# A graph-network kernel whose operator is built from slot products: other layout, other interleaving

## What was changed

- The four slot products of a bank write 100 neighbouring columns each (before: 25 runs of four, 16 apart); the one-hots of the second ring are stored so that the columns of one window are 4 elements apart (before 16); ScalarE's copy does the reordering.
- One half lookup, one group or two of slot products and one block alternate; before, whole lookups, whole sets of four groups and one to three blocks.
- Masks and sums of the edge scores stand between rings of chunks 2 and 3; the gathers of attributes no longer wait for the stored scales; each chunk has its own tile of sums; two rings of the next chunk but one are made early.
- The prologue: 128 instead of 112 columns of weights in the start products, key transposes among those of the features, key copies on ScalarE, small loads ahead of the degree's round trip, the degree summed by three adds and a short reduction, four PSUM banks for transposes and first products.

```diff
...
+KEYS_AT = 9
+WIN_BLOCKS = 22
...
+        cmp_all = cut(adj32, 0, NGRP * NW // 2 + 8, f16)
...
-        mr = cut(adj32, 14384, 2 * CH * P, f16).rearrange("p (q r e) -> p q r e", r=WD, e=P)
+        mr = cut(adj32, 14384, 2 * CH * P, f16).rearrange("p (r q e) -> p r q e", r=WD, e=P)
...
-        oh_hi = [cut(adj32, 20896 + 400 * i, 400, f16).rearrange("p (e b) -> p e b", b=NB) for i in range(2)]
+        oh_hi = [cut(adj32, 20896 + 400 * i, 400, f16).rearrange("p (h b e) -> p h b e", h=2, b=NB) for i in range(2)]
...
+        esw = [cut(adj32, 28480 + 16 * i, 16) for i in range(CH)]
...
-        ring2 = [cut(adj32, at, 800, f16).rearrange("p (c s) -> p c s", s=BATCH) for at in (34064, 38224)]
+        ring2 = [cut(adj32, at, 800, f16).rearrange("p (i c u) -> p i c u", c=HC, u=4) for at in (34064, 38224)]
...
+            return bank(4 + (NP2 * l + p) % 4 if l else (4, 5, 0, 1)[p % 4])
...
+            return bank(7 - p % 4)
...
+        def groups(b, n):
+
+            return range(b * KEEPS // n, (b + 1) * KEEPS // n)
...
-                pool.wait_ge(dnv_stored, 48)
                 pool.wait_ge(att_stored, 32)
                 pool.wait_ge(att_parts, 32)
-                window(0)
-                window(1)
+                pool.wait_ge(h_lo, NP2)
+                window_att(0)
+                window_att(1)
+                pool.wait_ge(dnv_stored, 48)
+                window_dinv(0)
+                window_dinv(1)
...
+            for i, v in enumerate((mlp_b, bn_g, bn_b)):
+                sp.dma_start(fcol[:, i, :, :], v.rearrange("l (h p) -> p (l h)", p=P), allow_slow_non_contiguous=True).then_inc(fcol_in, 16)
+            sp.dma_start(ewt[:, :, 0, 3], ew1.rearrange("l k n -> n (l k)"), allow_slow_non_contiguous=True).then_inc(ewt_in, 16)
+            for l in range(LAYERS):
+                sp.dma_start(ewt[:, l, 1, 0:3], ew2[l].rearrange("k n -> n k"), allow_slow_non_contiguous=True).then_inc(ewt_in, 16)
...
-                keep(1)
                 es_out(2)
                 es_in_slot(2)
+                keep(1)
...
+            act.wait_ge(turned_k, 1)
+            A.activation(key_i[:, 0:4 * PA], bank(0)[:, 0:4 * PA], ACT.Copy)
+            A.activation(key_i[:, 4 * PA:NW], bank(1)[:, 0:3 * PA], ACT.Copy).then_inc(key_kept, 1)
...
-                        A.activation(slot(q)[:, :, at:at + KG], win_bank(n).rearrange("p (b n) -> p b n", n=KG),
-                                     ACT.Copy).then_inc(win_kept, 1)
+                        A.activation(slot(q)[:, :, at:at + KG].rearrange("p b (u d) -> p b u d", d=WD),
+                                     win_bank(n).rearrange("p (u b d) -> p b u d", u=4, d=WD), ACT.Copy).then_inc(win_kept, 1)
...
+            for n in (64, 32, 16):
+                link(V.tensor_tensor(mr[0:PA, :, :, 0:n], mr[0:PA, :, :, 0:n], mr[0:PA, :, :, n:2 * n], ALU.add))
+            link(V.tensor_reduce(deg4[0:PA, :, :].rearrange("p q r -> p r q"), mr[0:PA, :, :, 0:16], AX.X, ALU.add))
...
-                    for to, vals, n in ((ring1[m % 2], slom, P), (ring2[m % 2], key2, HC)):
-                        last = V.tensor_tensor(to, iot_rep[:, 0:n, :], vals[:, w0:w0 + BATCH].unsqueeze(1).broadcast_to((P, n, BATCH)),
-                                               ALU.is_equal)
-                    last.then_inc(ring_ready, 1)
+                    V.tensor_tensor(ring1[m % 2], iot_rep, slom[:, w0:w0 + BATCH].unsqueeze(1).broadcast_to((P, P, BATCH)), ALU.is_equal)
+                    V.tensor_tensor(ring2[m % 2], iot_rep[:, 0:HC, 0:4].unsqueeze(1).broadcast_to((P, 4, HC, 4)),
+                                    key2[:, w0:w0 + BATCH].rearrange("p (i u) -> p i u", u=4).unsqueeze(2).broadcast_to((P, 4, HC, 4)),
+                                    ALU.is_equal).then_inc(ring_ready, 1)
...
+                    step(V.tensor_tensor(oh_hi[j % 2], shi_h[:, j * PIECE:(j + 1) * PIECE].rearrange("p (h e) -> p h e", h=2).unsqueeze(2)
+                                         .broadcast_to((P, 2, NB, HALF)), iot_rep[:, 0:NB, :].unsqueeze(1).broadcast_to((P, 2, NB, HALF)),
+                                         ALU.is_equal))
...
+                dve.wait_ge(key_kept, 1)
+                V.tensor_scalar(fa_i, key_i, 2, 1023, ALU.logical_shift_right, ALU.bitwise_and)
+                V.tensor_scalar(hi_i, key_i, 19, None, ALU.logical_shift_right)
+                V.tensor_scalar(fb_i, key_i, WD - 1, None, ALU.bitwise_and)
+                step(V.tensor_scalar(lo_i, key_i, 12, P - 1, ALU.logical_shift_right, ALU.bitwise_and))
+                V.scalar_tensor_tensor(key2, hi_i, float(WD), fb_i, ALU.mult, ALU.add)
+                step(V.tensor_tensor(mask, fa_i, iot_i, ALU.not_equal))
+                step(V.scalar_tensor_tensor(slom, mask, float(P), lo_i, ALU.mult, ALU.add))
+                dve.sem_inc(fields_ready, 1)
                 for p in range(NP2):
+                    if p < NBAT:
+                        ring(0, p)
...
-                for k in range(NBAT):
-                    ring(2, k)
-                dve.wait_ge(bc_in, 16)
+                ring(2, 0)
+                ring(2, 1)
+                ring(2, 2)
                 es_mask(0)
+                ring(2, 3)
+                ring(2, 4)
                 es_sum(0)
                 es_mask(1)
+                ring(2, 5)
                 es_sum(1)
+                es_mask(2)
+                ring(2, 6)
+                ring(3, 0)
+                es_sum(2)
+                es_mask(3)
                 es_low(0)
+                dve.wait_ge(bc_in, 16)
                 es_low(1)
+                ring(3, 1)
                 scale_out(0)
                 chunk_stats(0, 0)
-                ring(3, 0)
-                es_mask(2)
                 scale_out(1)
                 chunk_stats(0, 1)
-                es_sum(2)
                 for q in range(3, CH):
-                    es_mask(q)
-                    ring(3, q - 2)
                     es_sum(q)
-                    if q == 4:
-                        es_low(2)
-                ring(3, 5)
+                    if q + 1 < CH:
+                        es_mask(q + 1)
+                    ring(3, q - 1)
                 ring(3, 6)
+                es_low(2)
                 es_low(3)
+                ring(4, 0)
+                ring(4, 1)
                 scale_out(2)
                 chunk_stats(0, 2)
                 for c in range(3, CH):
                     if c + 1 < CH:
...
-                        for k in range(NBAT):
+                        for k in range(2, NBAT):
                             ring(c + 1, k)
                         es_low(c + 1)
+                    if c + 2 < CH:
+                        ring(c + 2, 0)
+                        ring(c + 2, 1)
...
+                    at = g * NW + q * WQ
+                    last = T.matmul(bank(q)[:, 0:1], cmp_all[:, at:at + P], ones_h[:, 0:1], start=(g == 0), stop=(g == NGRP - 1))
...
-                def windows(q, k):
-
-                    m = q * NBAT + k
-                    pe.wait_ge(ring_ready, m + 1)
-                    for i in range(BATCH // 4):
-                        n = m * (BATCH // 4) + i
+                def windows(q, gs):
+
+                    for v in gs:
+                        n = q * KEEPS + v
+                        m, i = n // 4, n % 4
+                        if i == 0:
+                            pe.wait_ge(ring_ready, m + 1)
                         if n >= 2:
                             pe.wait_ge(win_kept, n - 1)
-                        to = win_bank(n).rearrange("p (b u d) -> p u b d", u=4, d=WD)
                         for u in range(4):
-                            w = 4 * i + u
-                            last = T.matmul(to[:, u, :, :], ring1[m % 2][:, :, w], ring2[m % 2][:, :, w], start=True, stop=True)
+                            last = T.matmul(win_bank(n)[:, u * HC:(u + 1) * HC], ring1[m % 2][:, :, 4 * i + u],
+                                            ring2[m % 2][:, i, :, u], start=True, stop=True)
                         last.then_inc(win_done, 1)
...
-                y_pair(0, 0)
-                y_pair(0, 1)
                 for p in range(NP2):
-                    if p < NBAT:
-                        windows(0, p)
-                    if p + 2 < NP2:
-                        y_pair(0, p + 2)
+                    y_pair(0, p)
+                    if 2 <= p < NBAT + 2:
+                        windows(0, range(4 * (p - 2), 4 * (p - 1)))
                 pe.wait_ge(win_kept, KEEPS)
                 pe.wait_ge(y_lo, NP2)
                 pe.wait_ge(ew_lo, 1)
-                for j in range(PIECES):
-                    select(j)
-                    if j % 2 == 0:
-                        windows(1, j // 2)
-                    if j < NP2 - 1:
-                        block(0, 2 * j, parts)
-                        block(0, 2 * j + 1, parts)
+                for n in range(2 * PIECES):
+                    select(n)
+                    windows(1, groups(n, 2 * PIECES))
```

(142 more changed lines are left out.)

17 lines of the change are left out of this document (2 added, 15 removed).

## The program it belongs to

```python
for l in range(5):
    edge_fea = concat([edge_attr[:, 3:] @ ew1[l], edge_attr[:, 0:3] @ ew2[l]], axis=-1)
    msg = norm[:, None] * (h[row] + edge_fea)
    agg = segment_sum(msg, col, num_segments=n)
    h = relu(concat([h, agg], axis=1) @ mlp_w[l] + mlp_b[l])
    h = (h - mean(h)) * rsqrt(var(h) + eps) * bn_g[l] + bn_b[l]
    if l != 4: h = relu(h)
x = layernorm(x + h)
x = layernorm(x + mean_aggregate(x @ W + b))       # by in-degree
x = layernorm(x + two GCN convolutions of x)
x = layernorm(x + segment_sum((x @ W.T + b)[col], row))
```

## Baseline

| what | us |
| --- | --- |
| median of 3 runs (lowest, highest) | 1926.51 (1919.6, 1932.23) |
| the profiled execution, and its span | 1927.13, 1925.1 |
| first product of layer 0 (the chain of waits) | 75.53 |
| first lookup product | 122.70 |
| first blocks of chunks 3, 4, 5 follow the masks of | 375.95, 431.18, 485.83 |
| TensorE busy in the span | 1752.4 (91%) |
| VectorE, ScalarE, GpSimd busy | 824.0, 418.7, 109.7 |
| ScalarE's copy of four windows, mean | 0.504 |

### One profiled run, no edit

One profiled execution on the slowest core, in us unless ns is written; L12 is line 12 of the kernel. 1 busy time (PEld: TensorE's weight loads), 2 busy tenths in 40 slices (PEclk: granted clock), 3 DMA queues, 4 the chain that ended last, 5 costly groups with the idle time before them and its releaser, 6 DMA issues.

```text
span 1925.1 us, 23597 instructions
## 1 busy us (share of the span) xinstructions
PE 1752.4 (91%) x10003; PEld 1010.4 (52%) x10003; DVE 824.0 (43%) x1649; ACT 418.7 (22%) x872; POOL 109.7 (6%) x116
## 2 busy tenths in 40 slices
PE   6499986899979995999899989977999999999997
PEld 5367643455536553655555555544555555555554
DVE  6666535432337768421521162137334222433332
ACT  1231122223223002300410050026222111222111
POOL 1000036200000000000000000000000212000000
PEclk9967687787889998999999999989999999999999
DMA  5423404312350443134233315555544334465620
GB/s 155 161 78 132 147 13 139 121 59 74 107 190 1 142 166 121 66 127 163 75 131 120 120 60 182 145 135 117 120 133 158 129 120 133 166 121 120 144 74 29
DMA packets 351335, 225.99 MB, mean 117 GB/s; under 512 B 174898, under 2 KB 347597, under 8 KB 349430
## 3 DMA queue, kind: packets, MB, share of 16 engines
q1 hardware_dynamic: 350214, 221.98, 37.8%
q0 software_dynamic: 1008, 2.41, 0.4%
HBM read 150.08 MB, written 34.16 MB: 96 GB/s over the span
## 4 chain that ended last, share of the span: by engine, by line
PE 85%; DVE 8%; ACT 3%; POOL 2%; issue 2%; DMA 1%; SPq 0%; DVEq 0%; POOLq 0%; ACTq 0%
PE ps L1482 62%; PE ps L1624 7%; PE ps L1466 4%; PE ps L1499 4%; PE ps L1786 3%; PE ps L1636 3%; POOL adj L383 2%; PE ps L1513 1%; DVE work L916 1%; DVE adj L965 1%; DVE dop L958 1%; DVE adj L1187 1%; ACT adj L846 1%; DVE adj L968 1%; ACT adj L856 0%
## 5 line engine op out<-in xcount | busy, mean ns | idle before, releaser
L1482 PE MATMUL ps<-adj,work 128*128 128x448 f16 x4900 | 1014.4, 368 | 12.9 <-DVE adj L916 8.5
L1482 PEld LDWEIGHTS ps<-adj,work 128*128 128x128 f16 x4900 | 495.9, 102 | 488.2 <-issue 77.3
L1482 PE MATMUL ps<-adj 128*128 128x448 f16 x1400 | 267.5, 352 | 0.0
L965 DVE TENSOR_TENSOR adj<-ps,adj 128x448 f32<-128x448 f32 x70 | 43.4, 620 | 391.4 <-PE ps L1482 391.4
L1482 PEld LDWEIGHTS ps<-adj 128*128 128x128 f16 x1400 | 136.8, 98 | 126.0 <-issue 0.4
L1624 PE MATMUL ps<-adj 128*128 128x100 f16 x784 | 159.1, 371 | 34.7 <-DVE adj L1187 34.5
L704 ACT ACTIVATE adj<-adj,fcol 128x448 f32<-128x448 f32 x70 | 46.7, 668 | 547.6 <-DVE adj L968 547.6
L763 ACT ACTIVATE adj<-ps 128x400 f16<-128x400 f32 x196 | 98.7, 504 | 292.3 <-PE ps L1624 292.3
L916 DVE SCALAR_TENSOR_TENSOR work<-ps,work 128x448 f16<-128x448 f32 (+3 forms) x75 | 43.7, 614 | 250.4 <-ACT work L891 240.8
L1624 PEld LDWEIGHTS ps<-adj 128*128 128x128 f16 x784 | 106.8, 151 | 81.0 <-DVE adj L1187 39.1
L1187 DVE TENSOR_TENSOR adj<-adj 128x2048 f16<-128x2048 f16 x98 | 103.5, 1102 | 83.4 <-PE ps L1624 83.0
(11 more groups left out here) (158 smaller groups left out, 1012.1 us busy)
## 6 DMA issues: line engine op xcount, KB each, us to landing
adj<-adj_dram SPq DMA_DIRECT2D x42, 2800.0 KB, 10.0
adj_dram<-adj SPq DMA_DIRECT2D x7, 2800.0 KB, 10.1
adj<-slo_row SPq DMA_DIRECT2D x13, 1024.0 KB, 4.5
att_table<-adj SPq DMA_DIRECT2D x2, 3328.0 KB, 14.0
adj<-in_x SPq DMA_DIRECT2D x8, 640.0 KB, 9.0
adj<-in_L_gnn_mlp_w SPq DMA_DIRECT2D x10, 256.0 KB, 9.4
key_table<-adj SPq DMA_DIRECT2D x1, 1664.0 KB
dnv_table<-adj SPq DMA_DIRECT2D x1, 1664.0 KB
```

What stands on the lines that cost most here:

```text
L965: V.tensor_tensor(raw[:, h, at], acc[g % 2][h], bc[:, at], ALU.mult).then_inc(acc_read, 1)
L1482: last = T.matmul(acc[g % 2][h], part[:, a, b, h * P:(h + 1) * P], slot(g)[:, b, :], start=(b == 0 and a == 0), stop=ends)
```

## Forecast, written ahead of the run

TensorE was taken to set the pace until about 540 us, except where GpSimd multiplies edge scores. Savings of 62, 35, 25 and 15 make 137, with a few more about 142 off 1926.5: 1785 us, range 1735 to 1835.

## Timing with the edit

The kernel now needs 5.0% less time.

The kernel after takes 1829.05 us (four runs, 1827.78 to 1829.79) against 1924.54 us before; the ratio is 0.950 with a 95% interval of 0.9466 to 0.9533. The profiled execution spans 1825.9 us, 99 us less than before.

The account below looks back on a forecast made before the run.

Parts of the forecast that it names:

- A slot product falls from 192 ns to about 75, because of scattered reads or writes: Slot products on TensorE: runs in place of scattered access give some 75 ns each; 784 save about 90 us of TensorE.
- Chunks 3 to 5 take 34 us each and no longer 55: Building chunks 3 to 5: block, slot and linear products come to 30 us, 34 with waits; about 62 us saved.
- Building chunks 0 to 3 counts 35 us: Building chunks 0 to 3: faster slot products save 52 us, about 35 counting because ScalarE and VectorE come close behind.
- The edge scores start sooner and save 25 us: Edge scores, behind chunk 2's rings: seven GpSimd steps stay 6.6 us each but start some 25 us sooner; 25 saved.
- The prologue saves about 15 us: Prologue: the order of its loads, a shorter sum and wider start products save about 15 us.
- Some more from blocks beside the lookups at a better clock: Lookup stage: blocks beside the lookups at a better clock add a few us, taking 137 to about 142 saved.
- The way to slower: rings and copies made slow by runs of four, and hand-overs exposed by the fine alternation: VectorE's rings and ScalarE's copies slow, hand-overs exposed: 49 rings at 1 us more, 1975 us; chance of slower 0.02.

## Looking back

### Why the prediction was right, and where its terms were not

The main cause of the measured gain is the read of the slot products. A chunk of the graph operator is built from short matmuls, the slot products. Each of 784 of them streams 100 columns of a one-hot tile (a ring) that VectorE made; before, these stood 32 bytes apart and a product took 3.06 / 16 = 191 ns. With the ring stored so that they are 8 bytes apart, and nothing else changed, a product is 93 ns shorter and the kernel takes 1849.57 us instead of 1926.86 (one run): that alone is 77 us, where the whole change brings 95.5. With the contiguous write in PSUM alone it takes 1925.9 us. The order of the work without the layout gives 44.5 us (1882.34), of which some 22 overlap with the 73 of read and write layout together.

The forecast was 1785 us, a saving of 142; measured were 1829.05, a saving of 95.5 (99 between the two traces). Term by term:

- **A slot product falls from 192 ns to about 75, because of scattered reads or writes.** The mechanism holds for the read; the write does not matter. The size was off: 93 ns less for each and not 117 (median duration 371 to 278 ns), so about 98 in a row and not 75. The Trainium skill, page "SBUF — State Buffer", Specifications (TRN2), gives lines of 16 bytes that want at least two hits each for full bandwidth; 32 bytes apart gives one hit a line and 8 bytes two, and the runs agree (191 and about 98 ns). The Trainium skill, page "PSUM — Partial Sum Buffer", Specifications (TRN2), says that any non-contiguous pattern slows matmuls significantly; here runs of four in PSUM cost nothing (medians of 372 ns without them and 371 with them, and 278 ns both ways once the read is fast), and the measurement decides.
- **Chunks 3 to 5 take 34 us each and no longer 55.** They take 37.3 (111.8 / 3), which saved 53.5 us where 62 were expected. 112 x 93 ns = 10.4 us of the 17.8 saved in a chunk are the products themselves. The rest is not taken apart; it goes with a better clock and fewer waits: the granted clock is 0.92 in that stretch instead of 0.82, and the kernel with the old layout and the new order has 0.89 and 47.5 us a chunk.
- **Building chunks 0 to 3 counts 35 us.** This term failed for chunk 1, which is built beside the lookups (one-hot products that fetch the scale of every edge's source). The stage of chunk 0 brought 12 us, but the lookup stage got longer, 113.8 us for 105.3, though its 112 slot products alone take some 10 us less. The step taken for granted was that a finer alternation costs nothing: the chain was read as TensorE's alone, and the load of the next indices, which waits for TensorE and is waited for by VectorE, was not followed. In the kernel after these waits close a loop of 16.0 us for every two lookups. With whole lookups put back and all else as after, the kernel takes 1810.5 us and the stage 97.1. So the fine alternation of the lookups costs 18.5 us, two fifths of the 46 us that were missing.
- **The edge scores start sooner and save 25 us.** These are the sums of masked scales times edge attributes, a chain of VectorE and GpSimd. The earlier start came, its worth did not. GpSimd's first product starts 11.4 us behind the store of the scales, with which the lookups end, instead of 40.4: 29.0 sooner; but the end of the last comes only 21.3 us sooner (101.7 instead of 123.1), and the store of chunk 3 only 16.7 (123.2 instead of 139.9). This stage was to give these 25 us and, at a quarter of the 35 us for each chunk, an estimate, 17.5 more for chunks 2 and 3: here 26 us are missing, more than anywhere else. The read and write layout alone already brings 13.9 of the 16.7. What the masks between the rings are worth by themselves is 9.3 us: with only the masks put back behind the rings of chunk 2 the kernel takes 1838.32. The first of seven GpSimd products starts 16.8 us later then, the last only 9.5: with rings between the masks the first four need 36.1 us, and 28.6 with the rings ahead of them. That each product stays 6.6 us long was wrong, too; they take 7.1, since more of VectorE's rings run beside them (6.6 again with the rings put ahead).
- **The prologue saves about 15 us.** It saved 22.9 by the traces; no run takes it apart.
- **Some more from blocks beside the lookups at a better clock.** The reverse came about: the granted clock there fell from 0.66 to 0.50, while TensorE, never idle in that stage before, stood still for 15.5 us of it.
- **The way to slower: rings and copies made slow by runs of four, and hand-overs exposed by the fine alternation.** The first half did not come: a ring is 1.22 + 0.98 us as before where no GpSimd product runs beside it, a copy 0.50 us. The second half did, in the lookup stage: the waits that close its loop are the 18.5 us above.

So the direction and the main cause were right, and the sum was too high in two stages: the lookups, whose chain of waits went through a load and a second engine, and the edge scores, whose earlier start did not reach the end of their chain. The measured 1829 us lie 6 us below the upper end of the forecast's range, 1835, and there luck had a part: the prologue brought 8 us more than its 15, for no reason that the forecast gave. What stays open is how the 22.9 us of the prologue divide, how much of the chunks' gain the clock alone is worth, and why a slot product still takes about 98 ns and not 75.

### What to carry to other kernels

Look at the distance between neighbouring columns of the moving operand before that of the output: here 8 bytes instead of 32 halved the time of a short product, and the shape of its write changed nothing. Before work is interleaved more finely, follow the buffer of every step round, loads and the other engines' queues too: where a load waits for TensorE, and TensorE, through another engine's queue, waits for that load, large pieces of work leave room for the wait that small ones take away (here 18.5 us). A chain started sooner is worth only what arrives sooner at its end.

### What was not expected of the hardware

- The write of a product in PSUM, in runs of four columns 16 apart, took as long as 100 neighbours (medians of 371 and 372 ns over 784 products, and 278 ns for both with the faster read).
- The stationary operand (the weights) is read with its columns 32 bytes apart in the slot products of all these kernels, and 64 in the lookups, and yet lookup products follow each other every 1.90 us / 32 = 59 ns. The distance that cost the moving operand 93 ns a product costs the weight load of a lookup no such time.
- VectorE and GpSimd hold each other up, by who comes first. In the kernel after, a one-hot instruction of 1.2 us that met a GpSimd product (213.01 to 218.66 us) took 6.01 us:

```profile
213.73 6.01 DVE L1198 TENSOR_TENSOR adj<-adj 128x2048 f16<-128x2048 f16 x1 [0.87 <-PE ps L1658]
```

  while GpSimd products that start while such a one-hot instruction is running take 7.1 to 7.4 us instead of 5.6, and one that met two of them took 9.39. The Trainium skill, page "SBUF — State Buffer", section "Who interferes with whom", says that a VectorE instruction with two inputs in SBUF contends with a GpSimd instruction that reads SBUF, and that the order of issue decides who waits; the trace agrees.
- The mask of a lookup (L1216) takes 0.92 us where it took 0.57, and all that changed in it is that the one-hots are now read 32 bytes apart; the making of these one-hots fell from 0.98 to 0.58 us.
